# Second cross attention: the key or value piece moved ahead of the values and the turned scores, with earlier loads and another fold

## The diff under test

- In a round PE computes the first piece right behind the scores of segments 1 and 0 (and the fold), ahead of the values and the turned scores, in every round.
- The context's low halves are made in 6 slices of 534 columns in the last six rounds of a batch (before: 4 slices in rounds 3 to 6); the two staging tiles have a semaphore each and are loaded apart; ACT casts the high half in rounds 1, 3, 4, 5 (before 2, 3, 4, 5).
- The fold writes into the end of a piece's PSUM bank in place of the tail of the values' bank, so keys are cut as 384, 406, 406, 405 columns; it waits for the fourth piece of the next batch, and the seventh piece waits for the fold's copy. ACT copies the fold's result behind the first exponential (before: ahead of it).
- At the start the first four pieces come ahead of the queries, the exponential's table is loaded by a small activation, both contexts are loaded in the stage before, two pairs of keys are stacked ahead of the queries, and only four of the eight value pieces are computed ahead of the rounds; the other four stand in the first round. Batch 1's pieces are shifted by one round. DVE's and ACT's loops take the pieces in the same new order. The next stage's weights are loaded a batch later.

```diff
--- before.py
+++ after.py
@@ -1100,7 +1100,9 @@
             def _(sp):
-                load_context(sp, d, early, 0)
+                for b in range(2):
+                    for part in range(2):
+                        load_context(sp, d, early, b, part)
 
@@ -1167,7 +1169,8 @@
 
-NSPLIT = 4
+NSPLIT = 6
+THIRD = 534
 VW = 66
...
@@ -1202,33 +1205,41 @@
 
-def load_context(sp, d, c, b):
-
-    sp.dma_start(c.stA[:, :], d["ctxT"][bass.ds(b, 1), 0:P].rearrange("o p c -> (o p) c")).then_inc(c.ctx_in, 16)
-    for s in (0, 64):
-        sp.dma_start(c.stB[s:s + 64, :], d["ctxT"][bass.ds(b, 1), P:DC].rearrange("o p c -> (o p) c")).then_inc(c.ctx_in, 16)
-
-
-def high_context(eng, c, b, o, part):
-
-    hi, src = ((o.ah, c.stA), (o.bh, c.stB))[part]
-    eng.wait_ge(c.ctx_in, (b + 1) * 48)
+def load_context(sp, d, c, b, part):
+
+    if b > 0:
+        sp.wait_ge(c.split, 1 + (b - 1) * NSPLIT + 3 * (part + 1))
+        sp.wait_ge(c.cast, 1 + (b - 1) * 4 + 2 * (part + 1))
+    if part == 0:
+        sp.dma_start(c.stA[:, :], d["ctxT"][bass.ds(b, 1), 0:P].rearrange("o p c -> (o p) c")).then_inc(c.a_in, 16)
+    else:
+        for s in (0, 64):
+            sp.dma_start(c.stB[s:s + 64, :], d["ctxT"][bass.ds(b, 1), P:DC].rearrange("o p c -> (o p) c")).then_inc(c.b_in, 16)
+
+
+def context_arrived(eng, c, b, part):
+
+    if part == 0:
+        eng.wait_ge(c.a_in, (b + 1) * 16)
+    else:
+        eng.wait_ge(c.b_in, (b + 1) * 32)
     eng.sem_inc(c.begun, 1)
-    return hi[:, 0:M], src[:, :]
 
...
 
-    hi, lo, src = ((o.ah, o.al, c.stA), (o.bh, o.bl, c.stB))[n // 2]
-    s = slice(0, HALF) if n % 2 == 0 else slice(HALF, M)
-    pool.wait_ge(c.cast, 1 + b * 2 + n // 2 + 1)
+    part, third = n // 3, n % 3
+    hi, lo, src = ((o.ah, o.al, c.stA), (o.bh, o.bl, c.stB))[part]
+    s = slice(THIRD * third, min(THIRD * third + THIRD, M))
+    pool.wait_ge(c.cast, 1 + b * 4 + part * 2 + min(third + 1, 2))
     pool.tensor_tensor(lo[:, s], src[:, s], hi[:, s], ALU.subtract).then_inc(c.split, 1)
...
...
         pU = pUF[:, 0:65]
-        pF = pUF[:, 128:128 + KC * NQ].rearrange("p (n i) -> p n i", n=KC)
+        pF = pK[:, 0, BANK - KC * NQ:BANK].rearrange("p (n i) -> p n i", n=KC)
         pN = pE[:, 1, P:P + P // 2].bitcast(BF16)
@@ -1281,7 +1293,7 @@
 
-        KEYS = ((0, 402), (402, 400), (802, 400), (1202, M - 1202))
+        KEYS = ((0, 384), (384, 406), (790, 406), (1196, M - 1196))
         VG = [range(0, 2), range(2, 4), range(4, 6), range(6, 7), range(7, 9), range(9, 10), range(10, 12), range(12, MC)]
@@ -1295,10 +1307,16 @@
 
-        def beside(t, half):
-
-            i = 2 * (t % PAIRS) + half
-            return i if t < T2 and i < NP else None
+        def beside(b, t, half):
+
+            h, p = b + t // PAIRS, t % PAIRS
+            if h == 0 and p == 0:
+                return [(0, NKP + 4 + 2 * half + i) for i in range(2)]
+            if h == 0 and p < PAIRS - 1:
+                return [(1, 2 * (p - 1) + half)]
+            if h == 0:
+                return [(1, NP - 4 + 2 * half + i) for i in range(2)]
+            return [(h + 1, 2 * p + half)] if h < B - 1 and t < T2 else []
 
@@ -1318,31 +1336,30 @@
                         n, j = p // 4, p % 4
-                        if p == PAIRS - 1 and not first and not last:
-                            next_context(b + 2)
+                        if p == 5 and not first and not last:
+                            load_context(sp, d, c0, b + 2, 0)
                         if j == 0:
...
                             sp.dma_start(ks[32 * r:32 * r + 32, p, 0:M + 1], src[32 * j:32 * j + 32, n, 0:M + 1]).then_inc(ks_in[p], 16)
-
-                def next_context(b):
-                    sp.wait_ge(split, 1 + b * NSPLIT)
-                    sp.wait_ge(cast, 1 + b * 2)
-                    load_context(sp, d, c0, b)
-
-                next_context(1)
+                    if not first and not last:
+                        load_context(sp, d, c0, b + 2, 1)
+
                 sp.dma_start(ks[SHIFT:P, :, :].rearrange("p a c -> p (a c)").bitcast(F32), d["x1_ones"]).then_inc(ones_in, 16)
+                stack_keys(0, True, False, range(0, 2))
                 sp.wait_ge(qcl_done, 2 * KC)
...
                     stack_queries(j)
-                    stack_keys(0, True, False, range(j, j + 1))
-                next_context(2)
-                stack_keys(0, True, False, range(4, PAIRS))
-                load_weights(m, d, sp, "a1")
+                    stack_keys(0, True, False, range(j + 2, j + 3))
+                stack_keys(0, True, False, range(6, PAIRS))
+                for part in range(2):
+                    load_context(sp, d, c0, 2, part)
                 for b in range(1, B - 2):
                     stack_keys(b, False, False)
+                    if b == 1:
+                        load_weights(m, d, sp, "a1")
...
@@ -1360,8 +1377,8 @@
                         par = t // PAIRS
-                        if not last and 3 <= t % PAIRS < 3 + NSPLIT:
-                            low_context(pool, c0, b + par + 2, hl[par], t % PAIRS - 3)
+                        if not last and PAIRS - NSPLIT <= t % PAIRS:
+                            low_context(pool, c0, b + par + 2, hl[par], t % PAIRS - (PAIRS - NSPLIT))
 
@@ -1386,7 +1403,9 @@
                         pe.wait_ge(split, 1 + (b + 1) * NSPLIT)
-                        pe.wait_ge(cast, 1 + (b + 1) * 2)
+                        pe.wait_ge(cast, 1 + (b + 1) * 4)
+                    if i == 6:
+                        pe.wait_ge(f_done, 1 + max(b - 1, 0) * KC)
                     pe.wait_ge(kv_lo, 1 + b * NP + max(i - ahead, 0))
@@ -1458,7 +1477,6 @@
                                 pe.wait_ge(kv_lo, 1 + (b + par + 1) * NP)
-                                pe.wait_ge(f_done, 1 + (b + par) * KC)
                         pe.wait_ge(low_done, 1 + (k0 + t) * 2 + part + 1)
@@ -1470,6 +1488,8 @@
                         pe.wait_ge(u_done, 1 + k0 + (par + 1) * PAIRS)
+                        if b + par + 1 < B - 1:
+                            pe.wait_ge(kv_lo, 1 + (b + par + 2) * NP + 4)
                         for n in range(KC):
@@ -1477,13 +1497,11 @@
                     def beside_piece(t, half):
-                        i = beside(t, half)
-                        par = t // PAIRS
-                        if i is not None and not (last and par > 0):
-                            piece(b + par + 1, (par + 1) % 2, i, pK[:, i % 2, :], 1)
-                        elif last and t >= PAIRS and (t, half) != (PAIRS, 0):
+                        for bb, i in beside(b, t, half):
+                            piece(bb, bb % 2, i, pK[:, i % 2, :], 1)
+                        if last and t >= PAIRS and (t, half) != (PAIRS, 0):
                             pe.wait_ge(kv_lo, 1 + B * NP)
-                            keep_busy(pe, m, pK[:, half, :], 7)
+                            keep_busy(pe, m, pK[:, 1, :], 7)
 
@@ -1492,15 +1510,12 @@
                             fold_rows((t - 3) // PAIRS)
+                        beside_piece(t, 0)
                         valued = least <= t - 2 < T2
-                        first_pair = (t - 2) % PAIRS == 0
-                        if valued and not first_pair:
+                        if valued:
                             values(t - 2, 0)
...
                             turned_scores(t - 1, 0)
-                        beside_piece(t, 0)
-                        if valued and first_pair:
-                            values(t - 2, 0)
                         if now:
@@ -1512,14 +1527,18 @@
 
+                for i in range(4):
+                    piece(0, 0, i, RING[i], 4)
                 for n in range(KC):
...
                     mm.then_inc(q_mm, 1)
-                for i in range(NP):
+                for i in range(4, NKP):
                     piece(0, 0, i, RING[i % 5], 4)
-                pe.wait_ge(kv_lo, 1 + NP)
+                for i in range(NKP, NKP + 4):
+                    piece(0, 0, i, pK[:, i % 2, :], 1)
+                pe.wait_ge(kv_lo, 1 + NKP)
                 pe.wait_ge(q_done, KC)
@@ -1565,43 +1584,50 @@
                     def beside_piece(t, half):
-                        i = beside(t, half)
-                        par = t // PAIRS
-                        if i is not None and not (last and par > 0):
-                            if i == NKP:
-                                act.wait_ge(av_done, 1 + k0 + par * PAIRS)
-                            piece(b + par + 1, (par + 1) % 2, i, pK[:, i % 2, :], True)
+                        for bb, i in beside(b, t, half):
+                            if i == NKP and bb > 0:
+                                act.wait_ge(av_done, 1 + (bb - 1) * PAIRS)
+                            piece(bb, bb % 2, i, pK[:, i % 2, :], bb > 0)
 
...
 
+                        hi, src = ((hl[par].ah, c0.stA), (hl[par].bh, c0.stB))[part]
+                        s = slice(HALF, M) if half else slice(0, HALF)
                         if half == 0:
```

(75 more changed lines are left out.)

## The program it belongs to

```python
x = x + _L0_xattn_ref(_layernorm(x), ctx_768, ...)
x = x + _L0_attn_ref(_layernorm(x), ...)
x = x + _L0_ffn_ref(_layernorm(x), ...)
x = x + _L1_xattn_ref(_layernorm(x), ctx_768, ...)
x = x + _L1_attn_ref(_layernorm(x), ...)
x = x + _L1_ffn_ref(_layernorm(x), ...)

def _L1_xattn_ref(x, y, Wq, bq, Wkv, bkv, Wo, bo):
    N_HEADS = 16
    b, l, d = x.shape                     # 8, 64, 256
    m = y.shape[1]                        # 1601
    h = N_HEADS
    dh = d // h                           # 16
    q = (jnp.einsum('bld,ed->ble', x, Wq) + bq).reshape(b, l, h, dh)
    kv = (jnp.einsum('bmc,ec->bme', y, Wkv) + bkv).reshape(b, m, h, 2 * dh)
    k, v = (kv[..., :dh], kv[..., dh:])
    scale = 1.0 / jnp.sqrt(jnp.asarray(dh, x.dtype))
    att = jax.nn.softmax(jnp.einsum('blhd,bmhd->blmh', q, k) * scale, axis=2)
    out = jnp.einsum('blmh,bmhd->blhd', att, v).reshape(b, l, d)
    return jnp.einsum('bld,ed->ble', out, Wo) + bo
```

## Where the time went without the edit

| | us |
|---|---|
| median of 3 runs | 1074.96 (1072.99 to 1078.09) |
| the profiled execution's own time | 1075.99 |
| its span in the profile | 1074.1 |

### Its profile

One profiled execution on the slowest core, in us unless ns is written; L12 is line 12 of the kernel. 1 busy time (PEld: TensorE's weight loads), 2 busy tenths in 40 slices (PEclk: granted clock), 3 DMA queues, 4 the chain that ended last, 5 costly groups with the idle time before them and its releaser, 6 DMA issues. The chain is left out here.

```text
span 1074.1 us, 24967 instructions
## 1 busy us (share of the span) xinstructions
PE 985.8 (92%) x10080; PEld 695.2 (65%) x10085; DVE 647.7 (60%) x1409; ACT 585.1 (54%) x918; POOL 640.1 (60%) x363
## 2 busy tenths in 40 slices
PE   6779999999999999997998988799999999999987
PEld 2247777777777777775556655566666666777564
DVE  4635555555555555542377575677877877864776
ACT  4545555555555555552362524667777776642656
POOL 5247777777777777642031744589878878774000
PEclk9899999999999999998999999899999999999999
DMA  9179999999999998771400208743454342302000
GB/s 329 46 128 179 173 168 181 179 165 181 178 168 182 180 170 154 129 129 29 148 25 2 62 1 195 207 117 91 119 121 124 79 124 56 83 13 85 1 2 20
DMA packets 243701, 126.75 MB, mean 118 GB/s; under 512 B 223186, under 2 KB 224611, under 8 KB 242403
## 3 DMA queue, kind: packets, MB, share of 16 engines
q1 hardware_dynamic: 243586, 125.16, 55.9%
HBM read 48.81 MB, written 0.52 MB: 46 GB/s over the span
## 5 line engine op out<-in xcount | busy, mean ns | idle before, releaser
L423 POOL TENSOR_TENSOR pl<-prob,ph 128x1604 bf16<-128x1604 f32 x64 | 206.6, 3229 | 129.4 <-ACT ph L545 129.4
L1360 POOL TENSOR_TENSOR x_low<-x_prob 128x1024 bf16<-128x1024 f32 (+1 forms) x128 | 198.9, 1575 | 69.8 <-ACT x_prob L1560 66.0
L538 ACT ACTIVATE prob<-pS,nmax 128x1604 f32<-128x1604 f32 x64 | 102.3, 1598 | 200.7 <-DVE nmax L578 200.7
L501 PE MATMUL pU<-ctx_nh,pth 128*128 128x192 bf16 (+1 forms) x832 | 205.6, 247 | 4.9 <-DMA ptl<-pl 4.9
L501 PE MATMUL pU<-ctx_nh,ptl 128*128 128x192 bf16 (+1 forms) x832 | 205.4, 247 | 0.0
L501 PE MATMUL pU<-ctx_nl,pth 128*128 128x192 bf16 (+1 forms) x832 | 205.3, 247 | 0.0
L473 PE MATMUL pS<-ctx_ah,quA 128*128 128x400 bf16 (+1 forms) x512 | 152.1, 338 | 9.4 <-ACT prob L538 6.1
L571 DVE TENSOR_REDUCE mx<-pS 128x1 f32<-128x802 f32 x128 | 127.2, 994 | 24.7 <-PE pS L481 13.4
L588 DVE TENSOR_SCALAR u<-pU,rinv 128x192 f32<-128x192 f32 x64 | 26.7, 418 | 148.2 <-PE pV L509 146.3
L545 ACT ACTIVATE ph<-prob 128x1604 bf16<-128x1604 f32 x64 | 98.6, 1540 | 5.9
L473 PEld LDWEIGHTS pS<-ctx_ah,quA 128*128 128x128 bf16 x512 | 50.3, 98 | 61.3 <-issue 23.2
(11 more groups left out here) (438 smaller groups left out, 2321.3 us busy)
## 6 DMA issues: line engine op xcount, KB each, us to landing
x_ks<-x_kh SPq DMA_DIRECT2D x128, 100.1 KB, 2.2
stN<-in_ctxn SPq DMA_DIRECT2D x24, 288.0 KB, 3.5
x_ks<-x_kl SPq DMA_DIRECT2D x64, 100.1 KB, 2.2
x_stA<-in_ctxT SPq DMA_DIRECT2D x8, 800.5 KB, 5.7
x_stB<-in_ctxT SPq DMA_DIRECT2D x16, 400.2 KB, 7.4
stA<-in_ctxT SPq DMA_DIRECT2D x8, 400.5 KB, 4.0
stA<-in_ctxT SPq DMA_DIRECT2D x8, 400.0 KB, 4.0
stN<-in_ctxn SPq DMA_DIRECT2D x8, 384.0 KB, 3.9
```

What stands on the lines that cost most here:

```text
L423: pool.tensor_tensor(pl[:, k, 0:M0], prob[:, k, :], ph[:, k, 0:M0], ALU.subtract).then_inc(lo_done, 1)
L501: mm = pe.matmul(pU[:, 0:DC], pr[0:w, k, n, :], cx[0:w, n, :], start=(n == 0 and a == 0), stop=(n == MC - 1 and a == 2))
L538: act.activation(prob[:, k, :].rearrange("p (n c) -> p n c", n=4), banks[:, :, 0:KW], ACT.Exp, bias=nmax[:, k:k + 1], scale=SCALE, accum_o ...
L1360: pool.tensor_tensor(low[:, k, chunks, :], prob[:, k, chunks, :], high_bits(k, chunks), ALU.subtract).then_inc(low_done, 1)
```

## Expected

PE's in-order queue was taken to set the round in the second cross attention. +4.3 us a batch gave +28 over six and a half batches, the last batch +2, the start -13: +17, so 1092 us; predicted 1090, range 1070 to 1105.

## On the chip

Run time went up by 8.7%.

| | before | changed |
|---|---|---|
| median us | 1075.39 (4 runs) | 1168.71 (4 runs, 1163.29 to 1175.78) |
| ratio | | 1.0871, 95% interval 1.0806 to 1.0936 |
| span of the profiled execution | 1074.1 | 1174.0 |
| mean granted clock | 0.978 | 0.952 |
| second maximum of the first round starts | 668.42 | 676.60 |

The kernel became 8.7% slower. Of the 99.9 us between the two profiled spans 8.2 lie ahead of the first round's second maximum, 17.4 in batch 0, 67.7 in batches 1 to 6, 4.2 in batch 7 and 2.4 behind.

What follows compares the result with a forecast made beforehand.

Steps and rivals of the forecast that it cites:

- the order: Second cross attention, PE's queue: piece ahead of values and turned scores leaves 1.04 us lost every round, batch 40.2 against 37.8.
- the prediction's central step: PE's round: with the piece moved, only 0.24 us of matmuls fills the 1.28 us around the first exponential; 1.04 us lost.
- The forecast batch: Eight rounds in the second cross attention: 31.9 us of PE work plus 8 x 1.04 us lost makes 40.2 us.
- The last two batches: End of the second cross attention: the last batch, whose fill matmuls move too, was given +2 us.
- The fold: On PE, once a batch: waits for the fourth piece's low half on DVE, about 1.9 us more, making 42.1 us.
- The start: Ahead of the rounds: ACT's 10.8 us waits for stacked keys shrink and pieces move, together about -13 us.
- The last step: POOL's smaller context slices in the rounds: they relieve an engine that no longer limits; no size given.
- The sum: Whole kernel: all terms together +17 us, so 1092 us; slower was given chance 0.72.

## Afterwards

### Why the kernel became slower, and why more than predicted

The main cause is the new order on PE. With the order alone on the kernel before, the time went from 1077.4 to 1126.7 us; with only the order put back in the changed kernel it went from 1168.7 to 1099.0 us. So the order costs 49 us by itself and 70 us in company. The prediction had the order at about 18 us: 2.4 us a batch over six and a half batches, and 2 for the last. It costs in two ways:

1. In every round PE now waits for the first exponential. The turned scores, the exponential and the second turned scores share one PSUM tile, and the piece (a part of the next batch's projection, 0.85 us on PE) used to stand between them in PE's queue. This was the prediction's central step, and it held: 1.04 us of wait in every round was forecast from the old timeline, and the rows show PE's weight loads waiting 1.17 us and its matmuls up to 0.9. Over the stage, on two rows of the page of before and of after:

```profile
L1450 PE MATMUL x_pE<-x_qs,x_ks 128*128 128x128 bf16 x832 | 68.7, 221 | 9.5 <-ACT x_prob L1560 5.5
```

```profile
L1469 PE MATMUL x_pE<-x_qs,x_ks 128*128 128x128 bf16 x832 | 72.2, 228 | 60.8 <-ACT x_prob L1579 60.8
```

   PE's idle time ahead of these matmuls grew from 9.5 to 60.8 us, of which 7.0 are one wait in the first batch; with the order alone it was 54.4 us in 64 waits, none over 1.1. The forecast batch was 40.2 us from the order; with the order alone and its second effect taken away a batch took 41.6 us, and the kernel 1109.6 us, 32 us above the kernel before. The missing 1.4 us a batch lies largely in the rounds with value pieces, 5.17 us: PE's piece follows the scores so closely that it also waits about 0.3 us for DVE's low half of the piece two before, 7.5 us over five batches in that run, which the estimate left out. The last two batches were undervalued too: they took 64.6 us before and 75.8 in that run, 11.2 us more, where the forecast had some 3.

2. The first piece of a batch waits for the low half of the last piece of the batch before, which DVE makes behind the round's first maximum: 2.20 us of idle PE, and often half clock behind it (0.58 granted over the 2.1 us after one such wait, with the order alone). The prediction has no term for this one. It is 17.1 us of the order's 49.3: letting that one piece wait for one low half less brought 1126.7 down to 1109.6 us.

The fold was forecast to cost 1.9 us a batch, for the wait alone. The mechanism was right, a wait of 2.42 us behind DVE's first maximum and low half, and so was its own price: with the clock kept up the fold's round took 7.87 us where the fold as before took 5.9. The size of the term was not, since the forecast let PE's clock stand: with the fold put back the kernel took 1141.8 us, 26.9 us less, and the rounds at the fold give 4.0 us a batch, 24.3 in all, where 12 were forecast. The rest is PE's clock. Behind the wait it was granted 0.50 of full speed, 1.2 GHz, from 798.8 to 808.5 us, and the round took 10.45 us where the same round of another batch, at a clock of 1.00, took 7.93. That the clock follows from the idle time was tested: with some 2 us of idle matmuls put inside the two long waits, the fold's and the first piece's, the clock stood at 1.00 over the batch that was read, the fold's round took 7.87 us in each of batches 1 to 6, and the kernel 1151.8 us, 17.0 us less. The Trainium skill's page "TensorE: Matmul & The Clock Gate", Part 1, names the same two levels, 1.2 and 2.4 GHz, as set by how busy PE has lately been; the trace agrees (0.50 and 1.00).

The start was the step with the wrong sign. The prediction let it give back 13 us, since ACT's waits for stacked keys would shrink and pieces would move out of the way. The waits did go (10.8 us before, none after), but the second maximum of the first round came 8.2 us later (668.42 to 676.60), and the first batch took 63.3 us and not 45.9. The rows show three reasons:

- Ahead of the rounds, PE projects the queries behind four pieces. The low halves of the queries began on DVE at 658.67 (651.90 before) and took 6.50 us (2.74 before), since one of the four instructions took 4.51 us where its fellows take 0.74. DVE made the low halves of four key pieces behind them; PE waited 6.2 us for three of these and came back at half clock (0.50 from 666.8 to 672.4).
- ACT's cast of batch 2's context was moved from round 2 to round 1, where its load had not been issued, and ACT stood still for 10.24 us ahead of the first exponential, with PE at half clock.
- The shifted pieces put four into the last round of the first batch. It took 12.19 us where it had taken 5.16, 7.62 with the order alone and 8.21 in the changed kernel with the old order.

Of the 8.2 us 2.8 lie ahead of the first instruction that the change touches: POOL's first cast of the context came at 621.9 and not 619.1, and at 615.7 to 623.6 in four other kernels with this start. From the normalisation ahead of the stage to the first round's second maximum it was 27.7 us in each of three kernels with the old start and 31.3 to 32.5 in the five with the new one. Of the first batch's 17.4 us the order alone makes 5.4. No run undid the start's changes alone, so their price is read from the traces and not measured, and so is the share of each reason. It is also the larger part of what the changed kernel still loses with the old order: of its 21.5 us over the kernel before, 3.6 lie in that stretch ahead of the rounds and 8.0 in the first batch (53.9 against 45.9 us).

The last step was that POOL's smaller slices (1.20 us each, and 1.71 before, where the table of the kernel before has 1.9) bring nothing, because POOL no longer limits. Under the new order the rounds bear this out: those between the fold's and a batch's last took 4.9 to 5.4 us with the order alone, and as much with the smaller slices and the fold as before. With the old order put back, the six rounds that carried them took 27.3 us for 28.9, which is about 1.6 us a batch for the slices and the casts moved with them; no run separates the two. Moving the slices one round earlier in the changed kernel brought 5.2 us and not the 20 then expected: the profile named POOL's last slice as the end of the first piece's wait, but DVE's last low half ended only 0.6 us before it.

The sum was +17 us against +93 measured. By the rows some 30 us of the gap are the start (-13 forecast, +17 in the trace, without the 2.8 us ahead of the change and the 5.4 of the order), some 17 the first piece's wait, some 13 the fold beyond its own wait, mostly the clock, some 7 the plain rounds of five batches and some 8 the last two batches. These shares are estimates from the runs and traces named above, and they overlap, since parts undone alone and in company are not worth the same: that they nearly add up to the gap does not confirm them. So the steps that failed are the start's sign, the missing term for the first piece's wait, the fold's term without the clock, and the order's cost in the last batches.

### What to carry to other kernels

When an instruction block is moved within an in-order queue, ask two things: what it was filling where it stood (here the 1.3 us from the end of the first turned scores over the exponential to the second), and what every wait in it, the first of a batch above all, will meet at its new place: such waits were free only because they stood late. A wait of PE like those of 2.0 to 2.8 us here should be priced with the granted clock that a stretch of the trace shows behind it, and not by its own length. The releaser that the profile names is the last one; look for the next to last before counting on its removal.

### What the runs showed of the hardware

The clock fell behind waits of only 2.0 to 2.8 us on PE, and not each time: the same round took 7.93 or 10.45 us, in batches of one execution. Idle matmuls inside the wait made it 7.87 each time.

An instruction of DVE with two inputs in SBUF took 4.51 us in place of 0.74 while POOL split the context and then added a bias to x beside it. In the changed kernel, the group of four:

```profile
L1713 DVE SCALAR_TENSOR_TENSOR x_qcl<-x_oT,small,x_qch x4: 737/740/4510, 658.7 to 664.4; 128x512 bf16<-128x512 f32 x4
```

The numbers are shortest, median and longest in ns. Before, POOL's split began only at 655.78, behind these four, and none took over 0.751 us. The four other kernels with this start had one of 4.47 to 4.50 us each. That POOL is the cause is read from this coincidence; no run moved its work alone. The Trainium skill's page "SBUF — State Buffer", Who interferes with whom, says that such an instruction contends with a GpSimd one that reads SBUF; the trace agrees, with 3.8 us lost in one instruction, which ended at 663.2, while POOL was busy until 662.6.
